# Mixture-of-experts layer: all tokens through all experts, against routed slots gathered in blocks through DRAM

**Profiler page.** How to read it: one execution, slowest core, us unless ns; L and a number is a source line. 1 busy time by engine, 2 the same in 40 slices (tenths; PEclk the granted TensorE clock), 3 DMA queues, 4 the chain that set the end, 5 groups by cost and what they waited for, 6 DMA issues and landing times. The chain is left out here.

```text
span 1091.9 us, 20193 instructions
## 1 busy us (share of the span) xinstructions
PE 942.1 (86%) x6604; PEld 690.3 (63%) x6604; DVE 683.5 (63%) x2624; ACT 590.4 (54%) x1606; POOL 316.7 (29%) x461
## 2 busy tenths in 40 slices
PE   3999997868788888899999999997999953874898
PEld 2777774545555656677777777774777742473558
DVE  2556556676667676565666655653856577886631
ACT  2777775556667666666666666552333312552321
POOL 0333335655444552123233323334000000000090
PEclk9999998889999998999999999997999986897699
DMA  8300000000000000000000500002000040000000
GB/s 281 114 2 2 1 2 1 1 20 1 2 1 1 1 2 1 1 2 2 2 2 18 233 2 2 2 2 58 2 1 1 1 174 0 1 1 23 1 1 20
DMA packets 15548, 26.71 MB, mean 24 GB/s; under 512 B 2347, under 2 KB 12630, under 8 KB 14678
## 3 DMA queue, kind: packets, MB, share of 16 engines
q1 hardware_dynamic: 14934, 23.85, 6.2%
q0 software_dynamic: 512, 1.58, 0.7%
HBM read 24.90 MB, written 0.52 MB: 23 GB/s over the span
## 5 line engine op out<-in xcount | busy, mean ns | idle before, releaser
L309 POOL TENSOR_SCALAR arena<-arena,recip 128x256 f32<-128x256 f32 (+3 forms) x384 | 200.6, 536 | 438.0 <-DVE recip L272 437.9
L244 ACT ACTIVATE arena<-arena,negmax 128x256 f32<-128x256 f32 (+3 forms) x384 | 208.5, 544 | 74.0 <-DVE negmax L289 73.2
L201 PE MATMUL ps<-ident,arena 128*128 128x128 f32 x960 | 152.8, 281 | 15.5 <-DVE arena L264 12.1
L201 PEld LDWEIGHTS ps<-ident,arena 128*128 128x128 f32 x960 | 113.5, 143 | 67.3 <-issue 55.4
L289 DVE CUSTOM_DVE_ANT_0 arena<-ps,kmask_all 128x512 f32<-128x512 f32 x128 | 87.9, 691 | 92.5 <-PE ps L189 91.2
L189 PE MATMUL ps<-arena 64*128 64x256 f32 (+2 forms) x768 | 99.4, 378 | 4.3 <-DVE negmax L289 3.6
L213 PE MATMUL ps<-arena 128*64 128x128 f32 (+1 forms) x1280 | 98.6, 292 | 0.0
L213 PEld LDWEIGHTS ps<-arena 128*64 128x64 f32 x1280 | 70.5, 137 | 31.7 <-issue 25.9
L289 DVE CUSTOM_DVE_ANT_0 arena<-ps,mask 128x256 f32<-128x256 f32 x128 | 48.7, 422 | 66.2 <-PE ps L189 44.7
L264 DVE COPY arena<-ps 128x512 f32<-128x512 f32 (+1 forms) x128 | 83.4, 652 | 3.1 <-PE ps L201 3.0
L1376 ACT ACTIVATE arena<-ps 128x512 f32<-128x512 f32 x72 | 42.9, 597 | 71.0 <-PE ps L1335 71.0
(11 more groups left out here) (317 smaller groups left out, 1814.9 us busy)
## 6 DMA issues: line engine op xcount, KB each, us to landing
experts<-in_fc SPq DMA_DIRECT2D x1, 2304.0 KB, 10.4
experts<-in_proj SPq DMA_DIRECT2D x1, 2304.0 KB, 14.0
experts<-in_inter SPq DMA_DIRECT2D x1, 2048.0 KB, 10.2
experts<-in_output SPq DMA_DIRECT2D x1, 2048.0 KB, 15.6
arena<-in_L_ffn_wqkv SPq DMA_DIRECT2D x2, 768.0 KB
rows<-in_rows SPq DMA_DIRECT2D x1, 1090.0 KB, 6.7
arena<-in_L_xattn_Wkv SPq DMA_DIRECT2D x1, 1024.0 KB, 7.9
arena<-in_L_ffn_w SPq DMA_DIRECT2D x2, 341.0 KB
```

What stands on the lines that cost most here:

```text
L201: last = nc.tensor.transpose(net.ps[:, self.turn_bank + u % 2, dst:dst + P], net.probs[:, u % 4, src:src + P], net.ident[:])
L244: nc.scalar.activation(x, x, ACT.Exp, bias=net.negmax[:, u % 4, i:i + 1], scale=-1.0, accum_out=net.sums[:, u % 4, i:i + 1]).then_inc(self ...
L309: nc.gpsimd.tensor_scalar(x, x, net.recip[:, u % 4, i:i + 1], 1.0, ALU.mult, ALU.mult).then_inc(self.normed, 1)
```

**Starting point.**

- time, median of 3 runs: 1095.25 us (1094.72 to 1098.78)
- profiled execution: its time, its span: 1093.7 us, 1091.9 us
- TensorE (PE) busy: 942.1 us (86%)
- VectorE (DVE) busy: 683.5 us (63%)
- ScalarE (ACT) busy: 590.4 us (54%)
- GpSimd (POOL) busy: 316.7 us (29%)
- mean granted TensorE clock: 0.939 of full speed

**Computes.**

```python
def _mlp(x, w_fc, w_proj):
    return jnp.square(jax.nn.relu(x @ w_fc.T)) @ w_proj.T
flat = x.reshape(T, D)                      # T = 1024 tokens, D = 128
probs = jax.nn.softmax((flat @ router_w.T).astype(jnp.float32), axis=-1)
topk_p, topk_i = jax.lax.top_k(probs, 2)
topk_w = topk_p / jnp.maximum(topk_p.sum(-1, keepdims=True), 1e-09)
combine = jnp.zeros((T, E)).at[jnp.arange(T)[:, None], topk_i].add(topk_w)
out = jnp.zeros_like(flat)
for e in range(E):                          # E = 8, hidden width 512
    out = out + _mlp(flat, w_fc[e], w_proj[e]) * combine[:, e:e + 1]
out = out + _mlp(flat, shared_fc, shared_proj)
```

**Patch.** Layer 1's experts no longer see every token. After the router, each token's row, with its weight and its home index behind it, is scattered twice to a table in DRAM, to the slot given by expert and rank within the expert (a prefix count by products on TensorE). A map of at most 23 blocks of 128 slots is computed; each block's 128 rows are gathered by index, turned, multiplied by the `fc` and `proj` weights of the expert whose offset is read into a TensorE register, scaled by the rows' weights, and scattered to a second DRAM buffer in home order. That buffer (two rows for each token) is read back and added to `x_all`. The shared expert still runs on all tokens. The table is filled with blank rows during the attention layers. Besides, `keep_busy` puts products with an unused result on TensorE at several waits of this and the later stages; the clamp of the sums of squares in layer 0's key and query norms moves from a factor of 2^30 on VectorE into ScalarE's scale. 

```diff
+CAP1 = B * S
+NS = (2 * B * S + NE1 * (P - 1)) // P
...
+            sp.dma_start(net.table.rearrange("(p n) w -> p n w", p=P), net.blank[:].unsqueeze(1).to_broadcast([P, n, D + 2])).then_inc(net.table_ready, 16)
...
+def dve_route(nc, dve, link, net, logits, j, exp_in, exp_out):
+    n, r, ts = HT, net.small, slice(HT * j, HT * j + HT)
+    mx, sm, top, idx, idxf = r["mx"][:, ts], r["sm"][:, ts], r["top"][:, ts, :], r["idx"][:, ts, :], r["idxf"][:, ts, :]
+    e, eq, w2, probs = r["e"][:, ts, 0:NE1], r["eq"][:, :, ts, 0:NE1], r["w2"][:, ts, :], r["p8"][:, ts, :]
+    link(nc.vector.reduce_max(mx, logits, AX.X))
...
+    for c in range(2):
+        last = nc.vector.tensor_tensor(eq[:, c], iota, spread(idxf[:, :, c], NE1), ALU.is_equal)
+    link(last)
+    nc.vector.tensor_tensor(w2, top[:, :, 0:2], spread(sm, 2), ALU.mult)
+    return nc.vector.tensor_tensor(r["mask"][:, ts, :], eq[:, 0], eq[:, 1], ALU.add)
...
+def keep_busy(nc, net, bank, n):
+    for _ in range(n):
+        nc.tensor.matmul(net.ps[:, bank, 0:S], net.ident[:], net.iota[:], start=True, stop=True)
...
+    def pe_turn_tile(pe, i):
+        pe.wait_ge(gathered[i], 16)
+        if i >= 2:
+            pe.wait_ge(zT_copied, i - 1)
+        nc.tensor.transpose(net.ps[:, 5 + i % 2, 0:P], tiles[:, i, 0:D], net.ident[:]).then_inc(zT_turned, 1)
+    def copy_y(act, v):
+        act.wait_ge(y_ready, v + 1)
+        nc.scalar.activation(ys[:, v, :], net.ps[:, SHARED[v % 2], 0:D], ACT.Copy, scale=tiles[:, v, D:D + 1]).then_inc(y_copied, 1)
...
+            sp.wait_ge(net.returned, 16 * NS)
+            sp.dma_start(yin, net.back.rearrange("(c t p) d -> p c t d", p=P, c=2)).then_inc(net.back_loaded, 16)
+            sp.wait_ge(net.back_loaded, 16)
...
+            keep_busy(nc, net, 4, 4)
+            pe.wait_ge(var_ready, 1)
+            keep_busy(nc, net, 4, 3)
             pe_turn_half(pe, 0)
-            for g in range(G + 1):
-                if g == TURN:
-                    pe_turn_half(pe, 1)
-                if g % n == 0 and g < G:
-                    pe_logits(pe, g // n)
-                if g < G:
-                    e, j = groups[g]
+            pe_logits(pe, 0)
+            pe_shared(pe, 0)
+            pe_turn_half(pe, 1)
+            pe_logits(pe, 1)
+            pe_shared_out(pe, 0)
+            pe_places(pe, 0)
+            pe_shared(pe, 1)
+            pe_shared_out(pe, 1)
+            pe_places(pe, 1)
+            pe.wait_ge(map_ready, 1)
+            pe.wait_ge(relu_ready, 4 * halves)
+            for i in range(NS + 2):
+                if i == 0:
+                    pe_turn_tile(pe, 0)
+                if i < NS:
+                    weights = nc.tensor.value_load(tile_weights[0:1, i:i + 1], min_val=0, max_val=(NE1 - 1) * FF)
+                    pe.wait_ge(zT_copied, i + 1)
+                    if i >= 2:
+                        pe.wait_ge(h_squared, i - 1)
+                    nc.tensor.matmul(net.ps[:, i % 2, :], zTi[:, i % 2, :], fc[:, bass.ds(weights, FF)], start=True, stop=True).then_inc(h_ready, 1)
+                if 1 <= i <= NS:
+                    v = i - 1
+                    pe.wait_ge(h_squared, v + 1)
+                    if v >= 2:
+                        pe.wait_ge(hT_copied, v - 1)
                     for c in range(4):
-                        i = 4 * g + c
-                        if i >= 4:
-                            pe.wait_ge(hid_ready, i - 3)
-                        nc.tensor.matmul(net.ps[:, c, :], net.fc[:, e, c * P:(c + 1) * P], zT[:, j * BANK:(j + 1) * BANK],
-                                         start=True, stop=True).then_inc(fc_ready, 1)
-                if g >= 1:
-                    v = g - 1
-                    e = groups[v][0]
-                    pe.wait_ge(hid_ready, 4 * (v + 1))
-                    if v >= 2:
-                        pe.wait_ge(added, v - 1)
-                    if v == 1:
-                        pe.wait_ge(net.folded, 3)
-                    for t in range(4):
-                        for c in range(4):
-                            last = nc.tensor.matmul(net.ps[:, 4 + v % 2, t * P:(t + 1) * P], hid[:, v % 2, c, t * P:(t + 1) * P],
-                                                    net.proj[:, e, c, :], start=c == 0, stop=c == 3)
-                    last.then_inc(proj_ready, 1)
+                        last = nc.tensor.transpose(net.ps[:, 2 + v % 2, c * P:(c + 1) * P], hrow[:, v % 2, c * P:(c + 1) * P], net.ident[:])
+                    last.then_inc(h_turned, 1)
+                if i + 1 < NS:
+                    pe_turn_tile(pe, i + 1)
+                if i >= 2:
+                    v = i - 2
+                    pe.wait_ge(hT_copied, v + 1)
+                    if v < 2:
+                        pe.wait_ge(added, v + 1)
+                    else:
+                        pe.wait_ge(y_copied, v - 1)
+                    for c in range(4):
+                        last = nc.tensor.matmul(net.ps[:, SHARED[v % 2], 0:D], hT[:, v % 2, c * P:(c + 1) * P],
+                                                proj[:, c * D:][:, bass.ds(held[v % 3], D)], start=c == 0, stop=c == 3)
+                    last.then_inc(y_ready, 1)
+                if i < NS:
+                    held[i % 3] = weights
...
             copy_columns(act, 0)
-            for i in range(4 * G):
-                if i == 8:
-                    act_rsqrt_seed(nc, act, link, net, NT, var_ready, 2, seed_ready)
-                if i == 20:
-                    act_rsqrt_seed(nc, act, link, net, HT, var_ready, 3, seed_ready)
-                if i == 4 * (TURN + 1):
-                    copy_columns(act, 1)
-                if i % (4 * n) == 8:
-                    j = i // (4 * n)
-                    act.wait_ge(exp_in, j + 1)
-                    e2 = net.small["e"][:, HT * j:HT * j + HT, 0:NE1]
-                    nc.scalar.activation(e2, e2, ACT.Exp).then_inc(exp_out, 1)
-                act.wait_ge(fc_ready, i + 1)
-                if i >= 4:
-                    act.wait_ge(hid_ready, i - 3)
-                nc.scalar.activation(relu[:, i % 4, :], net.ps[:, i % 4, :], ACT.Relu).then_inc(relu_ready, 1)
+            act_rsqrt_seed(nc, act, link, net, NT, var_ready, 2, seed_ready)
+            both(0)
+            act_rsqrt_seed(nc, act, link, net, HT, var_ready, 3, seed_ready)
+            shared(0, range(0, 2))
+            copy_columns(act, 1)
+            exps(0)
+            shared(0, range(2, 4))
+            both(1)
+            exps(1)
+            shared(1, range(4))
+            for i in range(NS + 2):
+                if i < NS:
+                    act.wait_ge(zT_turned, i + 1)
+                    if i >= 2:
+                        act.wait_ge(h_ready, i - 1)
+                    nc.scalar.copy(zTi[:, i % 2, :], net.ps[:, 5 + i % 2, 0:P]).then_inc(zT_copied, 1)
+                if 1 <= i <= NS:
+                    v = i - 1
+                    act.wait_ge(h_ready, v + 1)
+                    act.wait_ge(*((h_squared, v - 1) if v >= 2 else (hid_ready, 4 * halves)))
+                    nc.scalar.activation(relu[:, v % 2, :], net.ps[:, v % 2, :], ACT.Relu).then_inc(h_relu, 1)
+                if i >= 2:
+                    copy_y(act, i - 2)
...
+            pool.wait_ge(net.table_ready, 16)
+            for j in range(halves):
+                pool.wait_ge(slots_ready, j + 1)
+                pool.wait_ge(copied, j + 1)
+                for t in range(HT * j, HT * j + HT):
+                    for c in range(2):
+                        nc.gpsimd.indirect_dma_start(out=net.table, out_offset=bass.IndirectOffsetOnAxis(ap=slots[:, c, t:t + 1], axis=0),
+                                                     in_=zx[:, c, t, :], in_offset=None).then_inc(net.scattered, 16)
+            pool.wait_ge(map_ready, 1)
+            pool.wait_ge(net.scattered, 16 * 2 * T)
+            for i in range(NS):
+                nc.gpsimd.indirect_dma_start(out=tiles[:, i, :], out_offset=None, in_=net.table,
+                                             in_offset=bass.IndirectOffsetOnAxis(ap=tile_rows[:, i:i + 1], axis=0)).then_inc(gathered[i], 16)
+            for i in range(NS):
+                pool.wait_ge(gathered[i], 16)
+                link(nc.gpsimd.tensor_copy(homes[:, i:i + 1], tiles[:, i, D + 1:D + 2]))
+                pool.wait_ge(y_copied, i + 1)
+                nc.gpsimd.indirect_dma_start(out=net.back, out_offset=bass.IndirectOffsetOnAxis(ap=homes[:, i:i + 1], axis=0),
+                                             in_=ys[:, i, :], in_offset=None, bounds_check=2 * T * P - 1, oob_is_err=False).then_inc(net.returned, 16)
+            pool.wait_ge(net.returned, 16 * NS)
...
+            def place(j):
+                ts = slice(HT * j, HT * j + HT)
+                for c in range(2):
+                    nc.vector.tensor_copy(zx[:, c, ts, D], r["w2"][:, ts, c])
+                    nc.vector.tensor_copy(zx[:, c, ts, D + 1], homes_of[:, c * T + HT * j:c * T + HT * (j + 1)])
```

(210 more changed lines are left out.)

76 lines of the change are left out of this document (62 added, 14 removed).

**Estimate beforehand.** The prediction took a chain across engines to bound the block loop, with the head exposed: 1095 + 35 (longer experts' stage) - 6 (extra products) + 8 (register reads, lower clock) = 1132 us, range 1108 to 1158 us.

**After the run.** New time over old: 1.0053, so slower.

The changed kernel takes 1101.58 us (median of 7 runs, 1099.07 to 1103.88) against 1095.25 us before. The ratio is 1.0053, with a 95% interval of 1.0037 to 1.0069: slower by half a per cent. The profiled execution of the change has a span of 1099.6 us, 7.7 us more than the profiled one of before.

A forecast was written before the change was run, and what follows sets the result against it.

The forecast's parts named there:

- The chain through ScalarE's queue: Block loop of layer 1's experts: linked steps on ScalarE, VectorE and TensorE take about 4.7 us a block, 23 blocks 108 us.
- The allowance of 8 us for register reads and a lower clock in the loop: Block loop: register reads and a lower clock may cost some 8 us, added to the forecast time.
- filling and draining the loop: Start and end of the block loop: 5 us on top of the 108 us for 23 blocks.
- The exposed head: Before the first block: routing and slots end near 767 us, sixteen scatters near 787 us, blocks start near 792 us.
- The tail: After the last block: last scatter, read-back of 1 MB and two additions add about 10 us; stage ends near 915 us.
- The later stages: Behind layer 1's experts: extra TensorE products give back 6 us over all, 4.4 us of it in one 20 us stretch.
- The way to the other side: Block loop at TensorE's own 3.1 us takes 37 us off, giving 1087 us; chance of faster by over 0.5%: 0.11.

**Why the prediction was wrong.**

The prediction was 1132 us with a range of 1108 to 1158 us; the kernel takes 1101.58 us, below the range. The direction was right: slower, and for the reasons named. The main cause of the outcome is that the routed stage, alone, costs 14.3 us: its block loop saves 42.1 us in the trace, while the head in front of it grows by 43.7 us and the tail by 12.0 us. The new clamp in layer 0's norms gives 3.2 us back and the extra TensorE products about 4 us.

- **The chain through ScalarE's queue: right as a mechanism, mis-sized as a term.** The forecast named the loop projection, result copy, tile copy, ReLU, square, transposes, tile transpose, and gave it 4.7 us a block. It was measured at 3.68 us. This is the step that failed: over 23 blocks it is 23 us. The largest part is the four transposes, taken as 1.1 us from the first timeline of the kernel before, which lies in a 20 us stretch with a granted clock of 0.66; in the loop the clock is 1.00, four transposes take 0.66 us, and the next tile's transpose starts 0.49 us after the first of them. Smaller parts are the tile's transpose (0.19 us to the projection's start, taken as 0.3) and ScalarE's steps: consecutive instructions start before the one in front has ended (0.27 and 0.15 us apart, taken as 0.3 and 0.3). The 0.3 us allowed for hand-overs were already inside the rows' starts. That the chain binds is shown: with the result copy moved one round later in ScalarE's queue the period fell to 2.6 us and the kernel to 1083.41 us.
- **The allowance of 8 us for register reads and a lower clock in the loop: not there.** The granted clock was 1.00 from 800 to 880 us, and the faster loop contains the same register reads. Together with the chain this explains 31 us.
- **Smaller misses, 2 us in all.** The forecast let the stage of the kernel before end near 880 us, but the next one began at 883.5 us, so 3.5 us too much was charged to the change; filling and draining the loop took 3.3 us, not 5. Against that the tail was 4 us too short and the gain behind the stage 3 us too large.
- **The exposed head: right by number, in part by luck.** The first block was forecast for 792 us and started at 792.0 us. But the stage itself began 2.9 us early; counted from its start the head was 3 us longer than forecast. The path was another, too. The forecast had the slots of both halves by 767 us and all sixteen scatters behind them. The second half's slots were ready only at 777.2 us, and the first half's eight scatters were hidden in front of them. With 12 of the 16 scatters gone, six of them of the second half, the first block started only 7.1 us earlier.
- **The tail: too short.** Forecast 10 us from the last block, measured 14.2 us: 1.9 us until the last return is issued, 2.2 us until the read-back is issued, 6.3 us until the additions can start, 2.5 us of additions, and 1.3 us to the next stage.
- **The later stages: right in kind.** 6 us were forecast, of which 4.4 us were seen in one stretch of 20 us whose granted clock was 0.78. With the clock at 0.91 the work of that stretch took 1.9 us less, and all behind the experts' stage 2.9 us less in the trace of the change. The same products gave 8.0 us on the kernel before. The Trainium skill, page "TensorE: Matmul & The Clock Gate", section "What's actually happening", says that the default state is throttled and that activity releases it. By that, products after a long wait begin slow, and the trace agrees: after 14.6 us of idle time twelve records took 5.46 us at a granted clock of 0.50, after 2.3 us they took 3.10 us at 1.00.
- **The clamp: missed.** The prediction has no term for it, and it gave 3.2 us by itself.
- **The way to the other side** was named: blocks at TensorE's own pace, taken as 3.1 us each. It was priced at 1087 us; the run that removed the chain took 1083.41 us, with blocks of 2.6 us.

**What to carry to other kernels.**

In a software pipeline, follow each engine's queue for one round and close the loop: a wait placed ahead of work that others need (here ScalarE's copy of an old result) sets the period although no engine is full; moving it by one round was worth 17 to 18 us. Replacing dense work by routed work pays only for what is left after the head and the tail, which have no dense work to hide behind: price both from the start of the stage, and find which inputs come last (here the slots of the second half): only what follows these is exposed. Take a duration for a loop from a stretch at the clock that the loop will have, and count by starts, not by sums of durations.

**What the runs showed of the hardware.**

- A VectorE instruction with two SBUF inputs and 32 elements per partition took 1.39 us instead of 0.19 us when it began while a GpSimd addition of two SBUF tensors was running, and both ended together (211.83 and 211.79 us). Six of the eight such clamps of the kernel before were held so. A one-input reduction of 64 elements at the same place took 0.22 us. The Trainium skill, page "SBUF — State Buffer", section "SBUF: two separate sides", describes an exclusive lock of a shared port pair, against which a VectorE instruction with two SBUF inputs counts too; the trace agrees with it. Six times some 1.15 us are 7 us of VectorE, of which 3.2 us reached the end.
- Indirect transfers of 128 rows of 512 or 520 bytes leave GpSimd every 1.25 to 1.27 us whether they gather or scatter, and every 1.95 us where an index copy of 0.2 us and its wait stand between them. They landed 2.2 to 2.5 us after issue.
- The extra products, which compute nothing that is used, made the kernel before 8.0 us faster, and the changed kernel about 4 us, a difference of other runs.
- The fill of the table, 4.7 MB written during the first layer's attention, took 38.1 us to land; in the kernel with it and with the old clamp the experts' stage began at 741.1 us, against 740.8 us before, so it cost nothing that shows.
